# One-hot selection of queries and target scores in bf16, with the tables in three bf16 parts

### Which function is being tuned?

```python
# layer 2: transformer attention, H = 8 heads of 32
scores = jnp.einsum('ehd,ehd->eh', Q[dst], K[src]) * SCALE
attn_max = jnp.zeros((n, H)).at[dst].max(scores)
w = jnp.exp(scores - attn_max[dst])
attn_sum = jnp.zeros((n, H)).at[dst].add(w)
w = w / (attn_sum[dst] + 1e-08)
out = jnp.zeros((n, H, D)).at[dst].add(V[src] * w[:, :, None])
...
# layer 3: graph attention
s1 = jnp.einsum('hnd,hd->hn', Wh, a1)
s2 = jnp.einsum('hnd,hd->hn', Wh, a2)
e = leaky_relu(s1[:, src] + s2[:, dst], 0.2)
attn = segment_softmax(e, dst)
out = segment_sum(attn[:, :, None] * Wh[:, src], dst)
```

### What does the change do?

The list of local targets, its broadcast and the one-hot matrix `oht` become bf16. The table that it selects from is held as three bf16 parts (`hi`, `mid`, `lo`) that sum to the float32 value, and three matmuls add up in PSUM where one float32 matmul stood. Layer 2's queries are split as they leave PSUM, tile by tile, with four VectorE operations where one copy stood; layer 3's scores are split once, ahead of the steps. Some buffers are allocated per stage rather than for the whole kernel.

```diff
-    ldst_seq = dram("ldst_seq", [ET * P])
+    ldst_seq = dram("ldst_seq", [ET * P], BF16)
...
+        def split(go, parts, of, rest, let_go=None):
+
+            v = nc.vector
+            hi, mid, lo = parts
+            go(v.tensor_copy(hi, of))
+            go(v.tensor_tensor(rest, of, hi, ALU.subtract))
+            if let_go is not None:
+                let_go()
+            go(v.tensor_copy(mid, rest))
+            go(v.tensor_tensor(lo, rest, mid, ALU.subtract))
...
-                        nc.vector.tensor_copy(table[:, bass.ds(it * 2 + s, 1), :].rearrange("p t f -> p (t f)"),
-                                              pO[s][0:NP, 2 * D:3 * D]).then_inc(taken[s], 1)
+                        n = [0]
+
+                        def go(ins):
+                            n[0] += 1
+                            ins.then_inc(s_split, 1)
+                            eng.wait_ge(s_split, it * 8 + (s * 4 + n[0]))
+                        split(go, [a[:, bass.ds(it * 2 + s, 1), :].rearrange("p t f -> p (t f)") for a in q_parts],
+                              pO[s][0:NP, 2 * D:3 * D], rest[:, :], lambda: eng.sem_inc(taken[s], 1))
...
-                bl = sb(c, tag + "bl", [NP, 4, GA * P])
-                oht = sb(c, tag + "oht", [NP, 2, GA * P])
+                bl = sb(c, tag + "bl", [NP, 4, GA * P], BF16)
+                oht = sb(c, tag + "oht", [NP, 2, GA * P], BF16)
+                rest = sb(c, tag + "rest", [NP, NTP, front]) if whole_of is not None else None
...
-                                ins = nc.tensor.matmul(pE[k % 2][:, i * front:(i + 1) * front], oht[:, k % 2, i * P:(i + 1) * P],
-                                                       table[:, bass.ds(own[i], 1), 0:front], start=True, stop=True)
+                                for j, part in enumerate(parts):
+                                    ins = nc.tensor.matmul(pE[k % 2][:, i * front:(i + 1) * front], oht[:, k % 2, i * P:(i + 1) * P],
+                                                           part[:, bass.ds(own[i], 1), :], start=j == 0, stop=j == 2)
...
+                        if whole_of is not None:
+                            go = Link(dve, blank)
+                            go.n = 5
+                            split(go, [a[:, :, :] for a in parts], whole_of[:, :, :], rest[:, :, :])
+                        dve.sem_inc(ready, 1)
                         steps(dve, work)
```

More of the change, by code:

```diff
@@ L81, in build, with dram @@
     top = ExitStack()
-    def dram(name, shape):
-        return nc.dram_tensor(name, shape, F32, kind="Internal").ap()
+    def dram(name, shape, dt=F32):
+        return nc.dram_tensor(name, shape, dt, kind="Internal").ap()
     edges = dram("edges", [EC + 1, P * 4])
     ordered = dram("ordered", [EC * P, 4])
-    ldst_seq = dram("ldst_seq", [ET * P])
+    ldst_seq = dram("ldst_seq", [ET * P], BF16)
     src_seq = dram("src_seq", [ET * P])
@@ L122, in build @@
         acc = sb(top, "acc", [NP, NTP, MW])
-        table = sb(top, "table", [NP, NTP, D])
         ident = sb(top, "ident", [P, P])
@@ L128, in build @@
         own_d = sb(top, "own_d", [1, ET], I32)
-        weight = sb(top, "weight", [P, ET])
-        rel_idx = sb(top, "rel_idx", [P, ET + 2 * LONG], I32)
         src_idx = sb(top, "src_idx", [P, ET + 2 * LONG], I32)
@@ L135, in build, with three_parts @@
         ldst = sb(top, "ldst", [P, ET])
[L136 to L139, removed]
         rstd = sb(top, "rstd", [NP, NTP])
         nmr = sb(top, "nmr", [NP, NTP])
+        early, queries, late = ExitStack(), ExitStack(), ExitStack()
+        table = sb(early, "table", [NP, NTP, D])
+        weight = sb(early, "weight", [P, ET])
+        rel_idx = sb(early, "rel_idx", [P, ET + 2 * LONG], I32)
+        srcq = sb(early, "srcq", [P, ET])
+        srcd = sb(early, "srcd", [P, ET])
+        spare = sb(early, "spare", [P, G0])
+        tri = sb(early, "tri", [P, P])
+        def three_parts(ctx, name, width):
+            return [sb(ctx, name + part, [NP, NTP, width], BF16) for part in ("_hi", "_mid", "_lo")]
+        def split(go, parts, of, rest, let_go=None):
[7 more added lines that the diff above has]
+            go(v.tensor_tensor(lo, rest, mid, ALU.subtract))
         def moments_on_vector(dve, of, st, s_st, s_sq, go):
@@ L305, in constants_and_edges @@
                 seqt = sb(c, "seqt", [ET // 4, 3, 4, P])
+                near = sb(c, "near", [ET // 4, 4, P], BF16)
                 blank_block = sb(c, "blank_block", [1, P, 4])
@@ L413, in _ @@
                                 act.dma_start(seq[i * q * P:(i + 1) * q * P].rearrange("(p e) -> p e", e=P),
-                                             seqt[:, k, i, :]).then_inc(s_seq, 16)
+                                             near[:, i, :] if k == 1 else seqt[:, k, i, :]).then_inc(s_seq, 16)
                         act.wait_ge(s_planes, 1)
@@ L557, in _ @@
                             dve.wait_ge(s_tr, k + 1)
-                            v.tensor_copy(seqt[:, k, :, :], p_tr[0:q, :, :]).then_inc(s_trc, 1)
+                            v.tensor_copy(near[:, :, :] if k == 1 else seqt[:, k, :, :], p_tr[0:q, :, :]).then_inc(s_trc, 1)
                         inner = plane[:, :, 1:P]
@@ L796, in layer2_in @@
             with ExitStack() as c:
+                rest = sb(c, "q_rest", [NP, D])
+                s_split = sem(c, "q_split")
                 wt = sb(c, "w2", [P, 2, 3 * D])
@@ L854, in put @@
                         nc.scalar.activation(wh[:, s, 0:H], pO[s][0:NP, D:D + H], ACT.Copy).then_inc(taken[s], 1)
-                        nc.scalar.activation(table[:, bass.ds(it * 2 + s, 1), 0:H].rearrange("p t f -> p (t f)"),
+                        nc.scalar.activation(s2[:, bass.ds(it * 2 + s, 1), :].rearrange("p t f -> p (t f)"),
                                              pO[s][0:NP, D + H:D + 2 * H], ACT.Copy).then_inc(taken[s], 1)
@@ L1093, in _, with attend @@
                             add(ITER - 1, q)
-        def attend(tag, table_of, front, floor=None, scale=1.0, slope=None):
+        def attend(tag, table_of, front, parts, whole_of=None, floor=None, scale=1.0, slope=None):
             dots = front == D
@@ L1132, in attend @@
                  scores_turned, level_made, ends_made, ends_turned, into_made, into_turned, enter_made, cuts_made, gap_made,
-                 prob_made, probs_turned, pcols_made, factor_made, factors_spread, step, swept, raised, bent, turning, blank) = (
+                 prob_made, probs_turned, pcols_made, factor_made, factors_spread, step, swept, raised, bent, turning, blank, ready) = (
                     sem(c, tag + n) for n in
@@ L1136, in attend @@
                      "scores_turned level_made ends_made ends_turned into_made into_turned enter_made cuts_made gap_made "
-                     "prob_made probs_turned pcols_made factor_made factors_spread step swept raised bent turning blank").split())
+                     "prob_made probs_turned pcols_made factor_made factors_spread step swept raised bent turning blank ready").split())
                 known = scored if dots else multiplied
@@ L1260, in work @@
                                 expand(it, k + 1)
-                        pe.wait_ge(blank, 5)
+                        pe.wait_ge(ready, 1)
                         steps(pe, work)
@@ L1303, in work @@
                                                      bias=ones[:, 0:1]).then_inc(oh_made, 1)
-                        act.wait_ge(blank, 5)
+                        act.wait_ge(ready, 1)
                         steps(act, work)
@@ L1615, in _ @@
                         sp.wait_ge(s_o, 16 * (len(cuts) + 1))
[L1617 to L1624, removed]
+        with early:
+            for run in (begin, add_by_source, collect, layer1_in, sum_relations):
+                run()
+        with queries:
+            q_parts = three_parts(queries, "query", D)
+            layer2_in()
+            attend("t2", kv_table, D, q_parts, floor=0.0, scale=SCALE)
+        with late:
+            table = sb(late, "table_of_ffn", [NP, NTP, D])
+            transformer_rest()
+        with ExitStack() as final:
+            s2 = sb(final, "s2", [NP, NTP, H])
+            s2_parts = three_parts(final, "s2", H)
+            layer3_in()
+            attend("t3", wh_table, H, s2_parts, whole_of=s2, slope=0.2)
+            last_layer_out()
 _INS = ['x', 'src', 'dst', 'edge_type_8', 'edge_weight', 'L0_gnn_weight', 'L1_gnn_weight', 'L2_gnn_Wq', 'L2_gnn_Wk',
```

### What does the profiler show before the change?

How to read it: one execution, slowest core, us unless ns; L and a number is a source line. 1 busy time by engine, 2 the same in 40 slices (tenths; PEclk the granted TensorE clock), 3 DMA queues, 4 the chain that set the end, 5 groups by cost and what they waited for, 6 DMA issues and landing times. The chain is left out here.

```text
span 3890.5 us, 49305 instructions
## 1 busy us (share of the span) xinstructions
PE 2504.5 (64%) x8908; PEld 1801.8 (46%) x8909; DVE 2116.7 (54%) x4813; ACT 1042.6 (27%) x2703; POOL 2207.6 (57%) x1878
## 2 busy tenths in 40 slices
PE   1666666666437555554777777777654677777874
PEld 0444444444213333333455555555454456666663
DVE  5444444444253333344378888888645355555555
ACT  0422222222112000000323333333354333333332
POOL 1288888888701777775066666666000366666661
PEclk9966666666569777777878888888887677666666
DMA  6377777777665333334277777677100345544543
GB/s 209 60 101 104 101 102 102 102 103 100 89 208 218 104 104 105 104 105 88 79 225 205 203 202 203 195 206 190 30 0 6 117 131 137 138 132 128 133 129 62
DMA packets 268682, 492.02 MB, mean 126 GB/s; under 512 B 50195, under 2 KB 157293, under 8 KB 265310
## 3 DMA queue, kind: packets, MB, share of 16 engines
q0 software_dynamic: 149504, 310.86, 38.9%
q1 hardware_dynamic: 117534, 179.30, 14.9%
q10 hardware_dynamic: 1600, 1.40, 0.1%
HBM read 373.88 MB, written 117.50 MB: 126 GB/s over the span
## 5 line engine op out<-in xcount | busy, mean ns | idle before, releaser
L993 POOL DMA_INDIRECT partial<-msg,idx x464 | 753.7, 1624 | 238.1 <-ACT msg L975 110.5
L1202 POOL DMA_INDIRECT t3rows<-wh_table,t3idx x464 | 498.5, 1074 | 495.4 <-DVE t3idx L1428 245.4
L1202 POOL DMA_INDIRECT t2rows<-kv_table,t2idx x464 | 488.8, 1054 | 385.0 <-issue 168.8
L1046 POOL DMA_INDIRECT g1msg<-rel_table,g1idx x464 | 440.9, 950 | 323.0 <-DVE g1idx L1083 181.9
L1059 PE MATMUL g1pM<-g1msg,g1oh 128*128 128x256 f32 x928 | 332.8, 521 | 270.9 <-DMA g1msg<-rel_table,g1idx 225.8
L956 PE MATMUL pE<-table,join 128*128 x928 | 405.3, 607 | 107.5 <-ACT join L969 105.0
L1241 PE MATMUL t3pM<-t3rows,t3oh 128*128 128x264 f32 x928 | 381.3, 580 | 87.4 <-DVE t3rows L1425 86.0
L1059 PEld LDWEIGHTS g1pM<-g1msg,g1oh 128*128 128x128 f32 x928 | 228.9, 258 | 374.8 <-issue 206.4
L1241 PE MATMUL t2pM<-t2rows,t2oh 128*128 128x264 f32 x928 | 294.6, 472 | 110.0 <-DVE t2rows L1425 109.8
L956 PEld LDWEIGHTS pE<-table,join 128*128 128x128 f32 x928 | 233.0, 294 | 238.1 <-issue 217.5
L1241 PEld LDWEIGHTS t3pM<-t3rows,t3oh 128*128 128x128 f32 x928 | 252.6, 285 | 159.9 <-issue 76.2
(11 more groups left out here) (337 smaller groups left out, 4165.3 us busy)
## 6 DMA issues: line engine op xcount, KB each, us to landing
bs<-src_seq SPq DMA_DIRECT2D x116, 256.0 KB, 4.0
t2bl<-ldst_seq SPq DMA_DIRECT2D x116, 256.0 KB, 4.9
t3bl<-ldst_seq SPq DMA_DIRECT2D x116, 256.0 KB, 4.1
rel_table<-ry SPq DMA_DIRECT2D x26, 1024.0 KB
partial<-acc SPq DMA_DIRECT2D x4, 3328.0 KB, 23.3
part<-partial SPq DMA_DIRECT2D x4, 3200.0 KB, 25.0
partial<-msg,idx POOLq DMA_INDIRECT x464, 4.5
g1msg<-rel_table,g1idx POOLq DMA_INDIRECT x464, 2.8
```

The lines of the kernel that those rows point to most:

```text
L993: nc.gpsimd.indirect_dma_start(partial, bass.IndirectOffsetOnAxis(ap=idx[:, q % R0, i:i + 1], axis=0), msg[:, q % R0, i, :], None, compute ...
L1046: nc.gpsimd.indirect_dma_start(msg[:, q, i, :], None, rel_table, bass.IndirectOffsetOnAxis(ap=idx[:, q, i:i + 1], axis=0)).then_inc(filled ...
L1202: nc.gpsimd.indirect_dma_start(rows[:, k, i, :], None, table_of, bass.IndirectOffsetOnAxis(ap=idx[:, k, i:i + 1], axis=0)).then_inc(gather ...
```

### How long did it take before?

| | before |
|---|---|
| median of 3 runs | 3881.45 us (3881.03 to 3882.03) |
| profiled execution | 3892.17 us, span 3890.5 us |
| TensorE matmul (PE) busy | 2504.5 us (64%) |
| TensorE weight load (PEld) busy | 1801.8 us (46%) |
| VectorE (DVE) busy | 2116.7 us (54%) |
| ScalarE (ACT) busy | 1042.6 us (27%) |
| GpSimd (POOL) busy | 2207.6 us (57%) |
| mean granted TensorE clock | 0.751 |

### Faster or slower?

About level: a run takes 0.43% less time than it did.

| | before | after |
|---|---|---|
| median time | 3881.92 us (6 runs, 3881.03 to 3890.90) | 3869.57 us (6 runs, 3855.16 to 3875.28) |
| profiled execution (span) | 3892.17 us (3890.5) | 3873.32 us (3871.5) |
| mean granted clock, profiled | 0.751 | 0.741 |

The ratio after to before is 0.9957, 95% interval 0.9938 to 0.9976: faster by 16.7 us (9 to 24); the two medians alone are 12.4 us apart. The prediction was 27 us. The times of the changed kernel spread over 20 us.

What follows compares the result with a forecast made beforehand. The prediction took VectorE to bound layer 2 and a loop through TensorE's float32 sums, the addition and the weighting to bound layer 3. Savings of 34 us less 5 and 2, about 27 us, gave 3854 us, between 3805 and 3895.

Steps and rivals of the forecast that it cites:

- VectorE sets the pace of layer 2, so what is cut there comes off the time: Layer 2: VectorE, busy 559.86 of 650 us, sets the pace while TensorE has 172 us to spare; only VectorE's share counts.
- The compare: Layer 2, on VectorE: 477 ns falls to about 0.33 us in bf16, 0.15 us a step, 17 us over 116 steps.
- VectorE's wait for the selection: Layer 2: this wait, 14.1 us in 95 steps, should go, saving another 17 us over 116 steps.
- Layer 3 "at zero": Layer 3: no gain, as its loop is untouched and the compare moves into VectorE's wait; the split costs 1 or 2 us.
- The cost of making the parts: Query projection: three more VectorE operations on each of 26 tiles mostly hide; 5 us charged for later release of PSUM.
- The clock as the way to the other side: Both attention layers: lower clock lengthens float32 sums; layer 2 gains nothing, layer 3 loses some 30 us, 3915 us; slower: 0.22.

### Why was the prediction half right?

The main cause, outright: the change brought 16.7 us (9 to 24) of the forecast 27, and most of it in layer 2 (changed there alone, the kernel was 14 us faster, 8 to 21; in layer 3 alone, 5, 2 to 10). Two parts carry it at about 10 us each: with the list of targets, and so the compare, in float32 again the kernel took 0.9983 of the time before instead of 0.9957 (10 us, 1 to 19), and with a fourth matmul that gave the selection its old length, 0.9984 (10 us, 2 to 19). In layer 2 the gain lies in the two of every four steps that the softmax chain leaves alone: together they took 11.56 and 11.68 us with float32 queries, 11.44 with four bf16 matmuls and 10.88 to 11.16 with three. That the clock took back the rest of the forecast is argued below, not shown.

- "VectorE sets the pace of layer 2, so what is cut there comes off the time": this step was mis-sized, 29 us forecast for the layer with its costs, 14 measured (8 to 21). One step in four, the one behind the softmax chain, is not VectorE's but TensorE's: in the trace of the changed kernel TensorE was idle for 4.51 us in the chain and ran the eight float32 sums behind it in 3.88 us at half clock instead of 2.04, and the softmax columns, for which VectorE waits, queue behind them. At half clock that step took 7.40 to 7.45 us with and without the change. The Trainium skill describes this (TensorE: Matmul & The Clock Gate, "HAM oscillation — how this bites in real kernels"): a wait between bursts can make TensorE begin each next burst at the lower rate. The trace agrees, 3.88 against 2.04 us, in 10 to 26 of the 28 such steps, execution by execution. VectorE's wait for the columns in layer 2 was 27.3 us before and 40.5 in the trace of the changed kernel, where 26 of the steps behind the chain ran at half clock, but 23.9 with the same instructions in an execution with only ten.
- The compare was forecast at 0.33 us and took 0.344 to 0.347. The term, 17 us for layer 2, was too large: the float32 list cost 10 us in both layers together. The Trainium skill has the step behind it (VectorE: DVE Perf Modes, "The perf-mode tier table"): a tensor-scalar operation goes from twofold speed in float32 to fourfold in bf16. The trace agrees: 479 ns fell to 347, and the 132 ns are 128 element times (512/2 less 512/4) of 1.03 ns; between VectorE's operations on 264 elements (429 ns) and on 1056 (1250 ns) an element costs 1.04.
- VectorE's wait for the selection, another 17 us, was to vanish. It shrank and did not vanish: where as many steps behind the chain ran at half clock, it was 6.9 us against 15.2 (ten steps each), and 18.0 against 29.2 with a fourth matmul in the selection (26 and 24). Three bf16 matmuls of 256 columns still cost three quarters of a float32 one, 1.31 us a step against 1.71, and at half clock the bf16 ones took about twice that. The Trainium skill's FP8 and Floating Point Precision, "TensorE Precision Notes", puts a true float32 product at four passes through the array; the trace agrees, 1.31/1.71 = 0.77 for three. By the run with the fourth matmul the shorter selection was worth about 10 us.
- Layer 3 "at zero" held for its main loop: TensorE's wait for the weighted rows went from 61.6 to 125.8 us, so the shorter selection became idle time. But 5 us were gained, which in the traces go with the bf16 list; which of its two effects, the shorter compare or half the bytes, brings them was not separated.
- The cost of making the parts, 5 us, was zero: TensorE's busy time in that stretch was 55.66 us before and 55.55 after, and layer 2 began at 1944.7 and 1944.4 us.
- The clock as the way to the other side came true in small: the clock fell, but layer 2 still gained and layer 3 did not slow. Over all runs the mean granted clock was 0.744 to 0.7455 in the three kernels whose layer 2 has three bf16 parts, 0.747 with four, and 0.750 to 0.751 where layer 2 is unchanged. What that costs can only be estimated. 24 discarded bf16 matmuls in TensorE's wait for each softmax chain raised the clock by 0.046 in the kernel before and took 85 us off, 18 us for 0.01; among repeated executions of one and the same unfilled kernel (100 in all) 0.01 of clock went with about 10 us. So 0.005 may be 5 to 9 us, of the 10 by which the forecast was too high. It is no further loss beside the terms above, but a possible reason why they came out small.

A pair of traces would have misled: it put 3 us of the gain in layer 2 and 13 in layer 3. Layer 2, with the same instructions, took 757.0 us in one execution and 777.8 in another, as 10 or 26 of the 28 steps behind the chain ran at half clock.

### What carries over to other kernels?

Before an instruction's saving is added up over all steps, sort the steps by what ends last in each: here one step in four hangs on TensorE, and a saving on VectorE turned into a wait there. Look at how fast TensorE runs just after each of its long waits; 24 bf16 matmuls on a constant tile in the wait for the softmax chain, whose results nobody reads, took 85 us off the kernel before, and together with the change 113. Where executions scatter by 20 us, judge a change of 15 us by repeated times of its halves, not by one trace of each kernel.

### What was not expected of the hardware?

- Filling TensorE's idle time sped the kernel up by five times as much as the change it was meant to explain: ratio 0.9781 without the change, 0.9708 with it.
- Matmuls of 8 bf16 columns cost little: queued up, the twelve of a layer 3 step start 0.03 us apart (about 0.33 us together, at half clock), where the eight float32 ones took 1.72 us. That does not hold everywhere: behind other matmuls of the same trace they start 0.12 us apart, 1.3 us together, at full clock.
